# Dots of a quantised attention in 64-row tiles, and another order of VectorE's work in an earlier self-attention

### What does this kernel compute?

```python
q = (x @ Wq + bq).reshape(B, N, H, Dh).transpose(0, 2, 1, 3)
k = (x @ Wk + bk).reshape(B, N, H, Dh).transpose(0, 2, 1, 3)
v = k
attn = softmax(einsum('bhnd,bhmd->bhnm', q, k) * C ** -0.5)
out = einsum('bhnm,bhmd->bhnd', attn, v).transpose(0, 2, 1, 3).reshape(B, N, C)
```

```python
qkv = fq_floor(fq_floor(h) @ fq_round(w_qkv))
q, k, v = split(qkv, 3)            # to 16 heads of 64
dots = fq_floor(einsum('bhnd,bhmd->bhnm', q, k) * temp)
attn = fq_floor(softmax(dots))
```

### Which lines change?

In the first self-attention the values' matmuls take the batches in the inner loop. VectorE adds a tile to X and takes its statistics one step later, and these two stand between other operations of the step; the loop has one step more at its end.

In the quantised attention K is cast whole, without zeros, and each head has matmuls of its own on 64 rows of TensorE: 64 matmuls of 32 columns for 32 of 64. Even and odd heads go to different PSUM banks. The copy to SBUF puts them in the old order, and the maximum is read from PSUM. TensorE now waits for the maximum too before a PSUM tile is used again.

```diff
@@ -1336,7 +1336,7 @@
             with eng.Fori(2, NT // 2 - 1) as j:
                 for r in range(2):
                     step(Step(2 * j + r, r, NT))
-            for g in range(NT - 2, NT + 1):
+            for g in range(NT - 2, NT + 2):
                 step(Step(g, g % 2, NT))
 
         @block.tensor
@@ -1379,8 +1379,8 @@
                     wait(pe, t_ev, g)
                     wait(pe, v_ok, g)
                     wait(pe, n_ok, g - 1)
-                    for b in range(BPT):
-                        for hg in range(HG):
+                    for hg in range(HG):
+                        for b in range(BPT):
                             last = nc.tensor.matmul(b_o[b * SQ:(b + 1) * SQ, hg * GW:(hg + 1) * GW],
                                                     ET[:, 1 - par, hg, b * SQ:(b + 1) * SQ], VB[:, 1 - par, b, hg, :],
                                                     start=True, stop=True, tile_position=(0, b * SQ))
@@ -1449,31 +1449,35 @@
 
             def step(s):
                 g, par = s.g, s.r
+                scores = b_s[:, :, 0:P].rearrange("p g (h k) -> p g h k", h=4)
+                o = b_o[:, 0:HG * GW].rearrange("p (g c) -> p g c", c=GW)
                 if s.on(0):
-                    scores = b_s[:, :, 0:P].rearrange("p g (h k) -> p g h k", h=4)
                     wait(dve, s_ps, g + 1)
                     wait(dve, d_ok, g - 1)
                     nc.vector.tensor_reduce(mx[:, par, :].rearrange("p (g h) -> p g h", g=HG), scores, AX.X, ALU.max
                                             ).then_inc(m_ok, 1)
+                if s.on(2):
+                    wait(dve, n_ok, g - 1)
+                    nc.vector.tensor_tensor(sh.X[:, ds(g - 2, 1), :], sh.X[:, ds(g - 2, 1), :],
+                                            ON[:, :, :, :].rearrange("p g h d -> p (g h d)").unsqueeze(1), ALU.add
+                                            ).then_inc(x_ok, 1)
+                if s.on(0):
                     wait(dve, m_ok, g + 1)
                     wait(dve, e_ok, g - 1)
                     nc.vector.tensor_tensor(DS[:, par, :, :, :], scores,
                                             bcast(mx[:, par, :].rearrange("p (g h) -> p g h", g=HG), 3, SQ),
                                             ALU.subtract).then_inc(d_ok, 1)
                 if s.on(1):
-                    o = b_o[:, 0:HG * GW].rearrange("p (g c) -> p g c", c=GW)
                     wait(dve, o_ps, g)
                     wait(dve, n_ok, g - 1)
                     nc.vector.reciprocal(rden[:, :, :], o[:, :, SQ:GW]).then_inc(r_ok, 1)
+                if s.on(2):
+                    tile_stats(nc, dve, sh, g - 2, x_ok, g - 1)
+                if s.on(1):
                     wait(dve, r_ok, g)
                     wait(dve, x_ok, g - 1)
                     nc.vector.tensor_tensor(ON[:, :, :, :], o[:, :, 0:SQ].rearrange("p g (h d) -> p g h d", h=4),
                                             bcast(rden[:, :, :], 3, HD0), ALU.mult).then_inc(n_ok, 1)
-                    wait(dve, n_ok, g)
-                    nc.vector.tensor_tensor(sh.X[:, ds(g - 1, 1), :], sh.X[:, ds(g - 1, 1), :],
-                                            ON[:, :, :, :].rearrange("p g h d -> p (g h d)").unsqueeze(1), ALU.add
-                                            ).then_inc(x_ok, 1)
-                    tile_stats(nc, dve, sh, g - 1, x_ok, g)
 
             run(dve, step)
             dve.wait_ge(x_ok, NT)
@@ -2259,10 +2263,10 @@
             sb, psum, sem = memory(nc, inner)
             Q8, K8 = sb("d_Q8", [P, 2, 8, P], I16), sb("d_K8", [P, 2, 8, P], I16)
             Q = sb("d_Q", [P, 2, 8, P], BF16)
-            K = sb("d_K", [P, 2, 8, BPT, 2, SQ], BF16)
+            K = sb("d_K", [P, 2, 8, P], BF16)
             b_qk = [psum("d_bq", (P, 2, 512)), psum("d_bk", (P, 2, 512))]
-            b_d = [psum(f"d_bd{i}") for i in range(2)]
-            qk_ps, k0_ok, chain = sem("d_qk_ps"), sem("d_k0_ok"), sem("d_chain2")
+            b_d = [psum(f"d_bd{i}", (P, 2, 512)) for i in range(2)]
+            qk_ps, chain, taken = sem("d_qk_ps"), sem("d_chain2"), sem("d_taken")
             q8_ok, k8_ok, q_ok, k_ok = sem("d_q8_ok"), sem("d_k8_ok"), sem("d_q_ok"), sem("d_k_ok")
             d_ps, dc_ok, dm_ok = sem("d_d_ps"), sem("d_dc_ok"), sem("d_dm_ok")
             block = inner.enter_context(nc.Block())
@@ -2275,6 +2279,10 @@
                         step(Step(2 * j + r, r, NT))
                 for g in range(NT, NT + lags):
                     step(Step(g, g % 2, NT))
+
+            def placed(g, par):
+                return (DOT[:, ds(g - 1, 1), :, :].rearrange("p t (a o) k -> p o (t a) k", o=2),
+                        b_d[1 - par][:, :, 0:8 * SQ].rearrange("p o (a k) -> p o a k", a=8))
 
             @block.tensor
             def _(pe):
@@ -2290,14 +2298,18 @@
                             last.then_inc(qk_ps, 1)
                     if s.on(1):
                         wait(pe, q_ok, g)
-                        wait(pe, k_ok, 2 * g)
+                        wait(pe, k_ok, g)
                         wait(pe, dc_ok, g - 2)
+                        wait(pe, dm_ok, g - 2)
+                        pe.sem_inc(taken, 1)
                         for a in range(8):
-                            for b in range(BPT):
-                                cols = slice(b * SQ, (b + 1) * SQ)
-                                last = nc.tensor.matmul(b_d[1 - par][cols, a * 2 * SQ:(a + 1) * 2 * SQ],
-                                                        Q[:, 1 - par, a, cols], K[:, 1 - par, a, b, :, :],
-                                                        start=True, stop=True, tile_position=(0, b * SQ))
+                            for odd in range(2):
+                                rows = slice(64 * odd, 64 * odd + 64)
+                                for b in range(BPT):
+                                    cols = slice(b * SQ, (b + 1) * SQ)
+                                    last = nc.tensor.matmul(b_d[1 - par][cols, odd, a * SQ:(a + 1) * SQ],
+                                                            Q[rows, 1 - par, a, cols], K[rows, 1 - par, a, cols],
+                                                            start=True, stop=True, tile_position=(64 * odd, b * SQ))
                         last.then_inc(d_ps, 1)
 
                 run(pe, step, 1)
@@ -2312,16 +2324,12 @@
                         for side, (dst, done, used) in enumerate(((Q8, q8_ok, q_ok), (K8, k8_ok, k_ok))):
 
                             wait(act, qk_ps, 2 * g + side + 1)
-                            wait(act, used, (1 + side) * (g - 1))
+                            wait(act, used, g - 1)
                             nc.scalar.activation(dst[:, par, :, :].rearrange("p a t -> p (a t)"),
                                                  b_qk[side][:, :, :].rearrange("p a t -> p (a t)"), ACT.Identity,
                                                  bias=floor_bias[:, :], scale=c("c_qkv")).then_inc(done, 1)
 
                 run(act, step, 0)
-
-            @block.gpsimd
-            def _(pool):
-                nc.gpsimd.memset(K[:, :, :, :, :, :], 0.0).then_inc(k0_ok, 1)
 
             @block.vector
             def _(dve):
@@ -2346,8 +2354,6 @@
                 link(nc.vector.tensor_copy(ni[:, 0:1], e_))
                 link(nc.vector.tensor_scalar(c("temp"), ni[:, 0:1], 1.0 / 4096, None, ALU.mult))
                 link(nc.vector.tensor_tensor(c("u_dot"), c("u_dot"), c("temp"), ALU.mult))
-                dve.wait_ge(k0_ok, 1)
-
                 def step(s):
                     g, par = s.g, s.r
                     if s.on(0):
@@ -2355,20 +2361,12 @@
                         wait(dve, d_ps, g - 1)
                         nc.vector.tensor_copy(Q[:, par, :, :], Q8[:, par, :, :]).then_inc(q_ok, 1)
                         wait(dve, k8_ok, g + 1)
-                        for o in range(2):
-                            rows = slice(64 * o, 64 * o + 64)
-                            nc.vector.tensor_copy(K[rows, par, :, :, o, :],
-                                                  K8[rows, par, :, :].rearrange("p a (b k) -> p a b k", b=BPT)
-                                                  ).then_inc(k_ok, 1)
+                        nc.vector.tensor_copy(K[:, par, :, :], K8[:, par, :, :]).then_inc(k_ok, 1)
                     if s.on(1):
                         wait(dve, d_ps, g)
-                        nc.vector.tensor_copy(DOT[:, ds(g - 1, 1), :, :].rearrange("p t h k -> p (t h k)"),
-                                              b_d[1 - par][:, :].unsqueeze(1).rearrange("p t c -> p (t c)")
-                                              ).then_inc(dc_ok, 1)
-                        wait(dve, dc_ok, g)
-                        nc.vector.tensor_reduce(mx[:, ds(g - 1, 1)],
-                                                DOT[:, ds(g - 1, 1), :, :].rearrange("p t h k -> p t (h k)"), AX.X,
```

(4 more changed lines are left out.)

### What does the profiler show before the change?

How to read it: one execution, slowest core, us unless ns; L and a number is a source line. 1 busy time by engine, 2 the same in 40 slices (tenths; PEclk the granted TensorE clock), 3 DMA queues, 4 the chain that set the end, 5 groups by cost and what they waited for, 6 DMA issues and landing times. The chain is left out here.

```text
span 2390.9 us, 77293 instructions
## 1 busy us (share of the span) xinstructions
PE 2052.2 (86%) x25546; PEld 1548.6 (65%) x25546; DVE 1637.3 (68%) x5609; ACT 1424.0 (60%) x3599; POOL 494.7 (21%) x1142
## 2 busy tenths in 40 slices
PE   5999999988889988999999999995554046799998
PEld 3777777766634677999999999994143024445454
DVE  4888888876764237877877877876988888531310
ACT  4999999986642226555555555554777577432322
POOL 2666666652204710000000000000000110000000
PEclk9999999999989999999999999997988555899999
DMA  3222222210016716455555565551000000100000
GB/s 90 84 81 81 81 81 81 81 54 1 2 27 132 155 38 152 100 124 125 107 124 123 107 125 122 108 118 46 0 1 0 0 2 3 50 5 5 9 4 14
DMA packets 260844, 158.08 MB, mean 66 GB/s; under 512 B 40816, under 2 KB 256768, under 8 KB 258304
## 3 DMA queue, kind: packets, MB, share of 16 engines
q1 hardware_dynamic: 260736, 156.65, 28.1%
HBM read 135.34 MB, written 21.23 MB: 65 GB/s over the span
## 5 line engine op out<-in xcount | busy, mean ns | idle before, releaser
L1204 ACT ACTIVATE c_PR<-c_PR,c_nmx 128x257 f32<-128x257 f32 x512 | 252.7, 496 | 69.4 <-DVE c_nmx L1251 69.4
L1247 DVE CUSTOM_DVE_ANT_0 c_PR<-c_b,c_MB 128x257 f32<-128x257 f32 x512 | 194.9, 423 | 127.7 <-PE c_b L1129 120.9
L693 ACT ACTIVATE a_PR<-a_SM,a_nmx 128x257 f32<-128x257 f32 x512 | 253.3, 498 | 4.0 <-issue 3.6
L1140 PE MATMUL c_b<-c_PT,c_C 32*128 32x128 f32 x8192 | 238.8, 272 | 4.9 <-DVE c_PT L1264 2.1
L1140 PEld LDWEIGHTS c_b<-c_PT,c_C 32*128 32x128 f32 x8192 | 232.2, 187 | 9.3 <-issue 5.6
L1129 PE MATMUL c_b<-c_cT,c_QP 128*128 128x257 f32 x1024 | 230.5, 383 | 0.8 <-ACT c_QP L1197 0.8
L740 DVE CUSTOM_DVE_ANT_0 a_SM<-a_bs,a_MB 128x257 f32<-128x257 f32 x512 | 187.9, 423 | 58.9 <-PE a_bs L563 36.3
L1129 PEld LDWEIGHTS c_b<-c_cT,c_QP 128*128 128x128 f32 x1024 | 191.8, 190 | 31.0 <-issue 1.3
L1264 DVE STREAM_TRANSPOSE c_PT<-c_PR 128x256 f32<-128x256 f32 x512 | 181.3, 412 | 0.0
L1209 ACT ACTIVATE c_OT<-c_b 128x512 f32<-128x512 f32 x128 | 76.4, 597 | 170.1 <-PE c_b L1140 170.1
L1097 POOL TENSOR_TENSOR c_XL<-quarter,c_PR 128x16 f32<-128x16 f32 x128 | 27.7, 216 | 663.6 <-DVE c_PR L1259 663.6
(11 more groups left out here) (503 smaller groups left out, 4744.5 us busy)
## 6 DMA issues: line engine op xcount, KB each, us to landing
c_C<-in_ctx_dram SPq DMA_DIRECT2D x512, 128.0 KB, 3.1
a_C<-in_ctx_dram SPq DMA_DIRECT2D x128, 128.0 KB, 2.2
ctxT_dram<-a_cT SPq DMA_DIRECT2D x128, 128.0 KB, 2.0
f_RWB<-f_rw_dram SPq DMA_DIRECT2D x32, 512.0 KB, 10.2
c_cT<-ctxT_dram SPq DMA_DIRECT2D x128, 128.0 KB, 3.2
a_MK<-in_mask_Bx1xSxS_bk_dram SPq DMA_DIRECT2D x128, 32.1 KB, 1.9
X<-in_x_dram SPq DMA_DIRECT2D x4, 512.0 KB, 6.1
g_h<-in_L_ffn_h_w_dram SPq DMA_DIRECT2D x2, 1024.0 KB, 6.8
```

The costliest lines, as they stand in the source:

```text
L693: nc.scalar.activation(PR[:, 1 - par, hg, :], SM[:, 1 - par, hg, :], ACT.Exp, bias=nmx[:, 1 - par, hg:hg + 1], accum_out=den[:, 1 - par, h ...
L1140: last = nc.tensor.matmul(banks[:, h, 0:P], C[rows, b, kb, :], PT[rows, b, kb, :, :], start=(kb == 0), stop=(kb == NKB - 1), tile_position ...
L1204: nc.scalar.activation(PR[:, b, hg, :], PR[:, b, hg, :], ACT.Exp, bias=nmx[:, b, hg:hg + 1], scale=SCALE, accum_out=den[:, b, hg:hg + 1]). ...
L1247: nc.vector.tensor_tensor_reduce(PR[:, b, hg, :], banks[:, hg, 0:SK], MB[:, :], 1.0, NEG1, ALU.add, ALU.max, mx[:, b, hg:hg + 1]).then_inc ...
```

### How long did it take before?

| | before |
|---|---|
| time, median of 3 runs | 2392.89 us (2392.44 to 2394.26) |
| the profiled execution: time, span | 2392.67 us, 2390.9 us |
| granted TensorE clock, mean share of full speed | 0.938 |
| TensorE matmuls, busy | 2052.2 us (86%) |
| VectorE, busy | 1637.3 us (68%) |
| ScalarE, busy | 1424.0 us (60%) |

### What was expected?

VectorE was taken to pace the dots' loop, with ScalarE next; the first self-attention was limited by a nearly as tight loop through exponential and transposes. 2392.9 - 9 (dots) - 4 (first self-attention) = 2380 us, range 2373 to 2388.

### What happened to the run time?

The kernel now needs 0.5% less time.

The changed kernel takes 2381.6 us (median of 5 runs, 2381.13 to 2383.28); the kernel before took 2392.89 us beside it. The ratio is 0.995, 95% interval 0.9938 to 0.9962: 11.3 us less.

A forecast was written before the change was run, and what follows sets the result against it.

The forecast's parts named there:

- 4 us from the first self-attention: First self-attention loop: 2.8 us of the exponential's wait for VectorE and about 1 us of earlier transposes, 4 us allowed.
- the permuted copy costs nothing: Quantised attention's dots, VectorE: the copy was counted at 0.69 us a tile, like the maximum, with nothing added for permuting.
- the size of the dots on TensorE: Dots' loop: 64 small dots for 32, with half the columns, take 0.2 to 0.4 us more than 0.48 us a tile.
- TensorE's waits take this up: Dots' loop: TensorE's waits can mostly take the extra 0.2 to 0.4 us a tile of the smaller dots.
- the way to a slower kernel that the forecast had named: Dots at twice or thrice 0.48 us delay ScalarE about 0.3 us a tile, permuted copy slows VectorE: 2399 us; slower 0.04.
- the dots' term: Quantised attention's dots: period falls from 2.65 to about 2.36 us, 0.29 x 31 = 9 us less.
- the next bound: Dots' loop: ScalarE, two evictions of 1.20 us overlapping slightly, needs 2.25 to 2.4 us a tile; VectorE about 2.2.
- copy and maximum follow without a wait: Dots' loop: together with K in one cast, this takes VectorE from 2.64 to about 2.2 us a tile.
- the exponential's wait for VectorE: First self-attention: the exponential waited 2.8 us for VectorE; all 2.8 us were allowed as gain.
- earlier transposes: First self-attention loop: transposes that come earlier give about 1 us.
- the gaps between dependent operations on VectorE: First self-attention: VectorE loses time there, 3.8 us before the addition to X alone; the new order fills these gaps.
- nearly this loop as the limit: First self-attention: scalar exponential, transposes, eviction, two small evictions, values, exponential again; nearly as tight, so the gain is limited.

### Why the prediction came out as it did

The forecast was 2380 us, by 9 us from the dots and 4 us from the first self-attention; measured were 2381.6 us. That this is so near is in part luck: the dots gave less than forecast and the rest of the kernel more.

The main cause is VectorE's cast of K. Before, zeros in K for the block-diagonal layout forced two casts of 64 partitions per tile, 418 ns each; the change casts 128 partitions in one operation of 426 ns. VectorE set the pace of this loop, at 2.66 us a tile whatever the granted clock of TensorE, so its period fell from 2.65 to 2.44 us on average (82.3 to 75.7 us from first to last dot). With the cast alone split again, and all else of the change kept, the stage took 82.6 us (about 2 us of them, by an estimate from its periods at either clock, are due to stretches at a lower granted clock), and the kernel 2388.2 us instead of 2381.6. The Trainium skill, VectorE: DVE Perf Modes, "Why `tensor_reduce` can't reduce along partition axis", says that each of the 128 partition lanes is an independent pipeline that streams along the free dimension; the trace agrees: 1024 elements per partition cost 418 ns on 64 partitions and 426 ns on 128.

Right: that the permuted copy costs nothing (682 ns for 692), and the size of the dots on TensorE. 64 matmuls of 64 rows and 32 columns cover 20.9/32 = 0.65 us a tile where 32 of 128 rows and 64 columns covered 0.48; the forecast allowed 0.2 to 0.4 us more and it was 0.17. That TensorE's waits take this up holds at every second tile, where it waits for ScalarE behind the dots. At the other the dots stand between the product of K and the next tile's product of Q, and ScalarE waits 0.39 us behind them: the way to a slower kernel that the forecast had named is at work there, on a small scale. No run made the dots shorter, so what these 0.17 us cost is not shown.

Mis-sized: the dots' term, 9 us forecast from a period of 2.36 us, 6.6 us measured. ScalarE was rightly named as the next bound, but its need was put too high and its waits too low. Its two evictions start 1.09 to 1.11 us apart, 2.19 us a tile where 2.25 to 2.4 were forecast, and every second tile of the changed kernel takes just these 2.19 us. At the others, 2.68 us, TensorE stands idle 0.38 us at the turn of its hardware loop, and ScalarE waits 0.39 us behind it; in all it kept waiting 7.7 us for the product of Q, where the forecast had hardly a wait. With four tiles in the loop's body the gap stands at every fourth tile, the stage took 73.4 us and the kernel 2377.8. Of the 6.2 us that ScalarE still waits there, 3.0 us lie in the first three tiles, 2.4 us in a stretch at a lower granted clock (products of up to 1.03 us for 0.62) and 0.8 us at the turns that are left.

Not separated in the forecast from the single cast: that copy and maximum follow without a wait. With the maximum read from the copy again, after its wait, the kernel took 2381.5 us and the stage 75.6: this part of the change is worth nothing here.

The first self-attention: 4 us forecast, made of 2.8 us of the exponential's wait for VectorE and about 1 us of earlier transposes. The wait went to 0.0 us and the period from 94.8/31 = 3.06 us to 2.93 us in the runs with either half of the change, about 4 us over the loop. From the eviction of its last normalised input to its last addition to X the stage took 106.9 us before and 102.0 us in the run that keeps both halves and reads the dots' maximum from the copy; the granted clock at the stage's start was the same in these two (0.73 and then 1.00), and the difference is 4.9 us. The changed kernel's own profile shows 103.8 us, with TensorE's clock low for longer there (0.50 and 0.59). The forecast's reason, the gaps between dependent operations on VectorE, is only half of it: with VectorE's order of before and only the values overlapped the kernel took 2382.2 us, and with VectorE's new order and the values slow 2382.6 us. As read from the trace, either one shortens the same chain from one tile's difference through exponential, values and VectorE to the difference two tiles on, and below it another loop takes over: the exponential, the transposes, their eviction and ScalarE's three other evictions. The forecast had named nearly this loop as the limit, with two of these evictions and with the values in it. That this one sets the period is read from the timeline, where it closes without slack (2.86 and 3.06 us in turn), and from the waits (the exponential none, the transposes 11.4 us for the exponential, their eviction 25.5 us for TensorE); no run took it apart.

With the dots' part alone the kernel took 2387.8 us beside 2393.6, 5.9 us less, which leaves about 5 us of the 11.3 for the first self-attention, like the 4.9 us of the two traces at the same clock.

### What carries over to other kernels?

Where VectorE sets the pace, count its operations and their elements per partition, not the partitions: a layout that lets one operation cover all 128 can be worth more matmuls on an engine that waits. Two edits that shorten the same loop don't add, so look for the next loop before adding their gains. When an engine's wait comes at every second pass of a hardware loop with two tiles in its body, look at what its releaser does at the turn. A stage that kept its period at a low granted clock while VectorE set the pace need not keep it afterwards, so look for such stretches before reading a gain from one profile.

### What did the runs show of the hardware?

The values' 32 matmul passes of a tile, 198 ns each, took 0.92 us when each batch's ran one behind another on the same 32 columns of TensorE, and 0.47 us when they went round the four groups of columns. The Trainium skill, TensorEngine Tiling (Array Packing), "Key Properties", says that different tiles can load and multiply in parallel; the trace agrees here, with half the time for the same matmuls.

The granted clock of TensorE at the first self-attention's start differed between runs of the same text. Windows of 4 us from 554 us on, columns as in their first line, changed kernel:

```profile
core 0: us, PE busy (x) PEld busy (x) DVE busy (x) ACT busy (x) POOL busy (x), PEclk, DMA share, GB/s
...
554.00:558.00 4.00, 3.46 (x46) 2.67 (x45) 2.15 (x4) 2.06 (x5) 1.10 (x2) 0.50 0.00 0
558.00:562.00 4.00, 4.00 (x81) 3.21 (x80) 1.71 (x5) 2.43 (x6) 1.04 (x1) 0.59 0.02 4
```

and the kernel with the maximum from the copy, whose first self-attention is the same:

```profile
554.00:558.00 4.00, 3.46 (x51) 2.59 (x50) 2.26 (x4) 2.44 (x6) 1.04 (x1) 0.73 0.00 0
558.00:562.00 4.00, 3.39 (x142) 2.52 (x140) 2.51 (x8) 3.25 (x9) 1.85 (x2) 1.00 0.02 4
```

In the first the clock lies at its lower level (0.50 of 2.4 GHz is 1.2) through the whole first window and most of the second; in the other it is back at full speed by the second. TensorE's matmuls had stood idle for ScalarE just before in both, 2.58 and 2.57 us, so this idle time does not tell them apart. The stage took 103.8 us in the one and 102.0 us in the other, from its last normalised eviction to the last addition to X, so the 3.1 us that the changed kernel's profile shows for it are 1.8 us short of what the same text gave in the other run.

The same shows in the dots. In the changed kernel the copies of the dots start 2.19 and 2.68 us apart in turn at full clock, and 3.10 us apart where the granted clock was 0.71 (1802 to 1806 us) and a product of Q took 1.03 us; in the kernel before, where VectorE set the pace, they stayed at 2.66 to 2.67 us at 0.63 (1782 to 1786 us) too.
